# Edge pass of a graph attention layer: scores from PSUM, weights in PSUM, broadcast local numbers, later VectorE stages

## What was changed

- The local numbers are stored once instead of in three forms, and loaded by a DMA that broadcasts them to all 128 partitions, two groups at a time. ScalarE makes `hotT` from them in two passes; the spreading matmul is gone.
- ScalarE no longer rectifies. VectorE reads `p_row` in two halves and takes the maximum with 0 and the multiplication in one instruction; the slope's factor goes into `attb` once.
- The sum of the rows' linear part and the logarithm (`put_linear`) moves from VectorE to ScalarE, one instruction per item.
- The exponential is written twice, to SBUF for the weights' own column and to PSUM (`p_weights`) for the weighting.
- The marks are spread one kind at a time into one PSUM region, and ScalarE copies all three to SBUF (before: one).
- VectorE's weighting lags by 12 groups instead of 10, TensorE's gain by 13 instead of 12, VectorE's adds by 14 instead of 11, the sweeps by 2 and 3 instead of 1 and 2, and VectorE's stages stand in another order.

```diff
-WEIGH, SUM = 10, 12
+WEIGH, SUM = 12, 13
...
 def load_locals(g):
-    if g.c % TURN == 0:
...
+    if g.c % 2 == 0:
+        r = g.slot(4)
+        wait(sp, parted, g.n - 2)
+        sp.dma_start(locals_[:, r:r + 2, :].rearrange("p a e -> p (a e)"),
+                     flat_locals[bass.ds(g.n * (G * P), 2 * G * P)].partition_broadcast(P)
+                     ).then_inc(locals_in[r // 2], 16)
...
-def scale(g):
+def scale(n):
+    def stage(g):
+        wait(v, summed, 2 * g.n + n + 1)
+        wait(v, scored, g.n - 1)
+        nc.vector.scalar_tensor_tensor(L[:, g.slot(2), PAIR * n:PAIR * (n + 1), :, 0:C],
+                                       p_row[:, n, :].rearrange("p (m h c) -> p m h c", h=H, c=C), 0.0,
+                                       attb[:, :].rearrange("p (h c) -> p h c", c=C).unsqueeze(1)
+                                       .to_broadcast([P, PAIR, H, C]), ALU.max, ALU.mult).then_inc(rectified, 1)
+    return stage
...
 nc.vector.tensor_tensor(
     W[:, g.slot(2), :, :, 0:C],
     rows[:, g.slot(RINGS), :, 0:D].rearrange("p n (h c) -> p n h c", c=C),
-    weights[:, parity(g), at:at + G, :].unsqueeze(3).to_broadcast([P, G, H, C]),
+    p_weights[:, parity(g), at * H:(at + G) * H].rearrange("p (n h) -> p n h", h=H)
+    .unsqueeze(3).to_broadcast([P, G, H, C]),
     ALU.mult).then_inc(weighed, 1)
...
-pipeline(v, GROUPS, [(0, scale), (0, put_linear), (0, set_open), (1 - SUM, add(0)), (-1, sweep), (0, score),
-                     (-2, bind), (-1, sweep_back), (-2, carry_over), (TURN - 1, list_ahead), (0, empty),
-                     (-2, raise_first), (-2, raise_last), (-2, shift), (-1, set_ends), (-WEIGH, weigh),
-                     (1 - SUM, add(1))], 2 * TURN)
+pipeline(v, GROUPS, [(-SUM - 1, add(0)), (-SUM - 1, add(1)), (0, scale(0)), (-2, set_open), (-WEIGH, weigh),
+                     (0, scale(1)), (-2, sweep), (-3, bind), (0, score), (-3, carry_over), (-2, sweep_back),
+                     (-3, raise_first), (-3, raise_last), (-3, shift), (-2, set_ends),
+                     (TURN - 1, list_ahead), (0, empty)], 2 * TURN)
...
-def rectify(n):
...
+def put_linear(g):
+    r = g.slot(RING)
+    wait(act, gathered[r], (g.turn(RING) + 1) * (16 * G))
+    wait(act, scored, g.n - 1)
+    for n in range(G):
+        last = nc.scalar.activation(L[:, g.slot(2), n, :, C:C + 1].rearrange("p h a -> p (h a)"),
+                                    rows[:, g.slot(RINGS), n, D:DL], ACT.Identity,
+                                    bias=s["logw"][:, bass.ds(g.n * G + n, 1)])
+    last.then_inc(linear, 1)
+
+def part(g):
+    wait(act, locals_in[g.slot(4) // 2], (g.turn(4) + 1) * 16)
+    wait(act, hot, g.n)
+    nc.scalar.activation(apart[:, :], locals_[:, g.slot(4), :], ACT.Abs, bias=s["iota_column"][:, 0:1],
+                         scale=-1.0).then_inc(parted, 1)
...
-    nc.tensor.matmul(p_local[:, :], s["one_row"][:, g.c % TURN, :], locals_[:, parity(g), :],
-                     start=True, stop=True).then_inc(locals_spread, 1)
```

More of the change, by code:

```diff
@@ L45 @@
 TURN = CHUNK // G
-KINDS = 3
 MARKS = 3
@@ L142, in build @@
             marks=dram("item_marks", (MARKS * QI * P, P), BF16),
-            local=dram("item_locals", (KINDS * QI * P, P), BF16),
+            local=dram("item_locals", (QI * P, P), BF16),
             node_tile=dram("item_node_tile", (QI * P, 1), I32),
@@ L150, in build @@
         s = dict(
-            ident=keep("ident", [P, P]), identb=keep("identb", [P, P], BF16),
+            ident=keep("ident", [P, P]),
             iota=keep("iota_row", [P, P]), ones=keep("ones_row", [1, P]),
@@ L154, in build @@
             own_block=keep("own_block", [P, BLOCKS]), to_blocks=keep("to_blocks", [BLOCKS, P]),
-            onward=keep("onward", [P, 2, BLOCKS]), one_row=keep("one_row", [KINDS * TURN, TURN, P], BF16),
+            onward=keep("onward", [P, 2, BLOCKS]),
             to_blocks16=keep("to_blocks16", [BLOCKS, P], BF16), less_one=keep("less_one", [H, H]),
@@ L258, in schedule @@
     keys_back, floored, logged = sem("keys_back"), sem("weights_floored"), sem("weights_logged")
-    local_kept, squaring = sem("local_kept"), sem("pool_squares")
+    local_kept = sem("local_kept")
     weights_done, breaks_done, edge_keys_in = sem("weights_done"), sem("breaks_done"), sem("edge_keys_in")
@@ L290, in schedule @@
         edge_keys = sb("edge_keys", [P, 2, QI])
-        local16 = sb("local16", [P, KINDS, QI, P], BF16)
-        rounded, squared = sb("rounded", [P, QI, P]), sb("squared", [P, QI, P])
+        local16 = sb("local16", [P, QI, P], BF16)
         no_weight = sb("no_weight", [P, QI, P])
@@ L314, in _ @@
                         ).then_inc(gathered[i], 16)
-                step = Chain(pool, squaring)
                 pool.wait_ge(local_done, 1)
[L318 to L323, removed]
+                nc.gpsimd.tensor_copy(local16[:, :, :], local[:, :, :]).then_inc(local_kept, 1)
             @block.sync
@@ L357, in _ @@
                 sp.wait_ge(local_kept, 1)
-                for kind in range(KINDS):
-                    sp.dma_start(d["local"][kind * QI * P:(kind + 1) * QI * P, :].rearrange("(q p) e -> p q e", p=P),
-                                 local16[:, kind, :, :]).then_inc(stored, 16)
+                sp.dma_start(d["local"].rearrange("(q p) e -> p q e", p=P), local16[:, :, :]).then_inc(stored, 16)
                 for kind in range(MARKS):
@@ L364, in _ @@
                                  marks[:, kind, :, :]).then_inc(stored, 16)
-                sp.wait_ge(stored, 16 * (3 + KINDS + MARKS))
+                sp.wait_ge(stored, 16 * (4 + MARKS))
                 sp.wait_ge(row_in, 16)
@@ L647, in edges @@
     locals_in, marks_in = [sem(f"g_locals_in{i}") for i in range(2)], [sem(f"g_marks_in{i}") for i in range(2)]
-    marks_spread = sem("g_marks_spread")
-    locals_spread, hot = sem("g_locals_spread"), sem("g_hot")
+    marks_spread, marks_kept = sem("g_marks_spread"), sem("g_marks_kept")
+    parted, hot = sem("g_parted"), sem("g_hot")
     summed, rectified, linear = sem("g_summed"), sem("g_rectified"), sem("g_linear")
-    scaled, scored = sem("g_scaled"), sem("g_scored")
-    turned, breaks_kept, swept = sem("g_turned"), sem("g_breaks_kept"), sem("g_swept")
+    scored = sem("g_scored")
+    turned, swept = sem("g_turned"), sem("g_swept")
     ends_set, ends_spread, bounded, carried = sem("g_ends_set"), sem("g_ends_spread"), sem("g_bounded"), sem("g_carried")
@@ L669, in edges @@
         rights = sb("rights", [P, 2, G // PAIR, 2 * D], F32R)
-        locals_ = sb("locals", [KINDS * TURN, 2, G * P], BF16)
+        locals_ = sb("locals", [P, 4, G * P], BF16)
+        apart = sb("apart", [P, G * P])
         hotT = sb("hotT", [P, 2, G, P], F32R)
@@ L675, in edges @@
         R = sb("R", [P, SPAN + 1])
+        M = sb("M", [P, 2, SPAN])
         F, K = sb("F", [P, 2, SPAN]), sb("K", [P, SPAN])
@@ L686, in edges @@
         far0, hot0, low = sb("far0", [H, P]), sb("hot0", [H, P]), sb("low", [H, H])
-        above, unit = sb("above", [P, 1]), sb("unit", [P, 1])
+        unit = sb("unit", [P, 1])
         weights = sb("weights", [P, 2, CHUNK, H])
@@ L695, in edges @@
         p_back = pb("p_back", [P, 512])
-        p_local = pb("p_local", [P, G * P])
-        p_mark = pb("p_mark", [P, 2, SPAN])
-        A, p_breaks = p_turn[:, 0:SPAN], p_back[:, SPAN:2 * SPAN]
+        p_weights = pb("p_weights", [P, 2, 512])
+        A, p_marks = p_turn[:, 0:SPAN], p_back[:, SPAN:2 * SPAN]
         p_ends = p_turn[:, SPAN:SPAN + 1 + 2 * BLOCKS]
@@ L764, in load_chunk @@
                         r = parity(g)
-                        wait(sp, marks_spread, k - 1)
+                        wait(sp, marks_spread, MARKS * (k - 1))
                         for kind in range(MARKS):
@@ L778, in _ @@
                              allow_slow_non_contiguous=True).then_inc(firsts_in, 16)
-                pipeline(sp, GROUPS, [(1, load_rights), (TURN, load_locals), (4, load_chunk)], 2 * TURN)
+                pipeline(sp, GROUPS, [(1, load_rights), (4, load_locals), (6, load_chunk)], 2 * TURN)
             @block.vector
@@ L785, in _ @@
                 nc.vector.memset(R[:, SPAN:SPAN + 1], 0.0)
-                v.wait_ge(cleared, 3)
+                nc.vector.tensor_scalar(attb[:, :], attb[:, :], 1.0 - SLOPE, None, ALU.mult).then_inc(matched, 1)
+                v.wait_ge(cleared, 2)
                 def list_sources(g):
@@ L800, in empty, with score @@
                         nc.vector.memset(acc[:, g.n * 10:(g.n + 1) * 10, :, :], 0.0).then_inc(emptied, 1)
-                def scale(g):
-                    wait(v, rectified, 2 * g.n + 2)
[L804 to L816, removed]
+                def scale(n):
[7 more added lines that the diff above has]
+                    return stage
+                def score(g):
+                    wait(v, rectified, 2 * g.n + 2)
                     wait(v, linear, g.n + 1)
@@ L827, in sweep @@
                         wait(v, turned, k + 1)
```

(90 more changed lines are left out.)

39 lines of the change are left out of this document (5 added, 34 removed).

## The program it belongs to

```python
N, E, D, H, C = 6250, 100000, 256, 8, 32
x_l = (x @ W_l + b_l).reshape(n, H, C)
x_r = (x @ W_r + b_r).reshape(n, H, C)
x_j = x_l[src]
g = leaky_relu(x_r[dst] + x_j, 0.2)
alpha = einsum('ehc,hc->eh', g, att) + log(edge_attr)[:, None]
amax = segment_max(alpha, dst)
ex = exp(alpha - amax[dst])
denom = segment_sum(ex, dst)
out = segment_sum(x_j * (ex / denom[dst])[..., None], dst) + bias
```

## Where the time went without the edit

| | |
|---|---|
| time, median of 3 runs | 2493.82 us (2482.12 to 2500.72) |
| profiled execution | 2500.04 us, span 2498.3 us, mean granted clock 0.892 |
| TensorE busy | 1906.9 us (76%) |
| VectorE busy | 1528.6 us (61%) |
| GpSimd busy | 1383.4 us (55%) |
| ScalarE busy | 1074.1 us (43%) |
| 600 to 1500 us (edge pass): gathers issued | 509, 560.9 us busy |
| 1200 to 1500 us: TensorE, VectorE, GpSimd, ScalarE busy | 241.8, 211.0, 189.0, 169.5 us |

### One profiled run, no edit

How to read it: one execution, slowest core, us unless ns; L and a number is a source line. 1 busy time by engine, 2 the same in 40 slices (tenths; PEclk the granted TensorE clock), 3 DMA queues, 4 the chain that set the end, 5 groups by cost and what they waited for, 6 DMA issues and landing times. The chain is left out here.

```text
span 2498.3 us, 41065 instructions
## 1 busy us (share of the span) xinstructions
PE 1906.9 (76%) x9699; PEld 1555.2 (62%) x9700; DVE 1528.6 (61%) x2834; ACT 1074.1 (43%) x2788; POOL 1383.4 (55%) x1370
## 2 busy tenths in 40 slices
PE   0198457888787888787787888788975889999980
PEld 0076345666566666665666666666754879999970
DVE  3765446666666667675667667666867753333334
ACT  0111135555555555564555555555654413323320
POOL 0466736656565666666567566656714365555530
PEclk9998679889898889899999899988986589999995
DMA  4266544545454455554455455545526312222218
GB/s 139 46 227 222 152 124 146 153 143 159 139 155 146 144 154 164 150 159 146 145 165 159 139 159 156 148 150 156 172 68 209 134 56 72 70 69 72 70 53 307
DMA packets 207957, 349.38 MB, mean 140 GB/s; under 512 B 46824, under 2 KB 106096, under 8 KB 207616
## 3 DMA queue, kind: packets, MB, share of 16 engines
q0 software_dynamic: 53760, 150.08, 21.7%
q1 hardware_dynamic: 133096, 177.36, 21.5%
q10 hardware_dynamic: 20936, 20.41, 2.3%
HBM read 292.88 MB, written 56.04 MB: 140 GB/s over the span
## 5 line engine op out<-in xcount | busy, mean ns | idle before, releaser
L733 POOL DMA_INDIRECT rows<-left_rows,idx x896 | 989.3, 1104 | 604.2 <-issue 562.3
L1123 PE MATMUL p_gain<-W,hots 128*128 128x264 f32 x1792 | 541.5, 430 | 240.5 <-ACT W L1026 137.5
L1055 PE MATMUL p_row<-rights,hotT 128*128 128x256 f32 x1792 | 558.6, 395 | 96.2 <-ACT hotT L966 54.7
L1057 PE MATMUL p_row<-rows,ident 128*128 128x256 f32 x1792 | 579.7, 407 | 0.0
L1123 PEld LDWEIGHTS p_gain<-W,hots 128*128 128x128 f32 x1792 | 351.7, 207 | 344.8 <-issue 227.6
L958 ACT ACTIVATE L<-p_row 128x512 f32<-128x512 f32 x448 | 265.9, 594 | 694.4 <-PE p_row L1057 330.5
L1055 PEld LDWEIGHTS p_row<-rights,hotT 128*128 128x128 f32 x1792 | 362.4, 208 | 178.9 <-issue 91.9
L923 DVE TENSOR_TENSOR acc<-acc,p_gain 128x264 f32 x448 | 190.3, 425 | 384.7 <-PE p_gain L1123 172.9
L805 DVE TENSOR_TENSOR L<-L,attb 128x1024 f32<-128x1024 f32 x224 | 272.9, 1218 | 94.3 <-issue 66.6
L1015 ACT ACTIVATE far<-iota_row,dl 128x128 f32<-128x128 f32 x896 | 305.0, 392 | 0.0
L1057 PEld LDWEIGHTS p_row<-rows,ident 128*128 128x128 f32 x1792 | 300.5, 206 | 0.0
(11 more groups left out here) (250 smaller groups left out, 1838.2 us busy)
## 6 DMA issues: line engine op xcount, KB each, us to landing
rights<-right_rows SPq DMA_DIRECT2D x448, 256.0 KB
rows<-left_rows,idx POOLq DMA_INDIRECT x896
right_rows<-p_parts SPq DMA_DIRECT2D x50, 256.0 KB, 2.0
c_rows<-results SPq DMA_DIRECT2D x12, 1024.0 KB, 13.4
w<-in_L_ffn_W SPq DMA_DIRECT2D x16, 512.0 KB, 6.4
left_rows<-p_y SPq DMA_DIRECT2D x50, 132.0 KB, 1.9
kept_rows<-X ACTq DMA_DIRECT2D x50, 128.0 KB, 2.0
X<-kept_rows SPq DMA_DIRECT2D x7, 896.0 KB, 10.0
```

Of the source, the lines that this page charges most:

```text
L733: nc.gpsimd.indirect_dma_start(out=rows[:, g.slot(RINGS), n, :], out_offset=None, in_=d["left"][:, :], in_offset=bass.IndirectOffsetOnAxis ...
L1055: nc.tensor.matmul(to, hotT[:, g.slot(2), i, :], rights[:, g.slot(2), n, part * D:(part + 1) * D], start=(part == 0), stop=False)
L1057: last = nc.tensor.matmul(to, s["ident"][:, :], rows[:, g.slot(RINGS), i, 0:D], start=False, stop=True)
L1123: last = nc.tensor.matmul(p_gain[:, n, 0:D + H], hots[:, g.slot(2), i, :], W[:, g.slot(2), i, :, :].rearrange("p h c -> p (h c)"), start=( ...
```

## Timing with the edit

Run time went up by 9.2%.

The kernel after takes 2719.81 us (median of 10 runs, 2698.84 to 2743.87), the kernel before in the same comparison 2485.0 us. The ratio is 1.092, 95% interval 1.0878 to 1.0962: slower by 9%. The forecast was 2285 us. Some executions of a kernel run slower than its others, and the ratios here compare fast executions alone, so a ratio can differ by some tenths of a per cent, once by 0.9%, from the quotient of the two medians. The profiled execution of the kernel after took 2663.34 us, somewhat less than its median, so absolute sums from its trace come out lower than the timed loss.

A forecast was written before the change was run, and what follows sets the result against it. GpSimd was taken to set most of the time: 80 us of gathers, the pause (90 us together) and 7 us of buffer waits make 97 us per body; 16 us saved over 14 bodies, slightly discounted, gave 2285 us, range 2200 to 2400.

The forecast's parts named there:

- GpSimd sets most of it: Loop body of 16 groups, 113 us: 64 gathers need 90 us, one pause 9.35 us, about 14 us waiting for free buffers.
- The gather's price: GpSimd's gathers: about 0.95 us each alone, so 64 x 1.25 = 80 us per body, 90 us with the pause.
- Why the gathers got shorter: Gathers beside VectorE's multiplies: 1.92 us with two SBUF operands, about 0.95 us alone; the change gives both multiplies a PSUM operand.
- The later stages take VectorE's adds off TensorE's current round, so fewer waits chain: VectorE's adds against TensorE's round: with fewer chained waits, 7 us of buffer waits are kept per body of 97 us.
- The durations: Per group: VectorE about 4.9 us, ScalarE 5.0 with chunk work, TensorE's round 4.96 to about 4.3; VectorE's 512-element scale 0.75 us.
- The way to slower that was named: Gathers and broadcast: if every pause reaches TensorE, a body takes 118 us, the kernel 2565 us; slower by over 1% 0.05.
- The lead: Gathers ahead of their use: weighting at 12 instead of 10 groups leaves them 3 groups of lead instead of 5.

## Afterwards

### Why the prediction was wrong

**The main cause.** The change ties TensorE to VectorE once per group, with no slack. VectorE's adds moved to the head of its round, 14 groups back, and TensorE's gain, 13 groups back, writes the PSUM bank that the add of the same round has to empty (the gain has two banks, one for each half of a group). That closes a ring: gain, second half of the sum, VectorE's scale, score, next add, next gain. In calm stretches a turn takes 5.06 us, hardly more than the 4.96 us of a calm round before. What costs time is that the ring takes in VectorE's extra work on a chunk's groups and every pause of either engine: the mean group went from 7.1 to 7.9 us, and between 700 and 1600 us the gain waited 184.6 us for the add, where it waited 10.6 us before. In 100.1 of the 184.6 us VectorE had itself just waited for a completion that came late by the record (the last section), and passed that wait on. With these lags and this order of VectorE's stages alone in the old kernel the time rose by 6.6%, to 2657.84 us, and the gain waited 207.4 us for the add, with hardly a late completion (4.0 us). With the gain given four banks instead of two and the second exponential left out, on top of the changed kernel with its weights read from SBUF, the idle time before the gain fell from 237.2 to 0.2 us and the time from 2615.84 to 2494.91 us. So of the loss of 9.2% some 4.6 points are the gain's bank (with the second exponential, 5.3 us of 900 us of ScalarE's time, in them); reading the weights from PSUM is another 3.4 (1.092 to 1.058 with them read from SBUF); 1.2 points stay over the old kernel (1.0121, interval 1.0025 to 1.0217). The shares depend on the order in which things are undone: in the changed kernel, moving the adds alone to 13 groups back, behind the scale and the score, gave back 2.4%.

**"GpSimd sets most of it": wrong, and the step that made the forecast gain.** The forecast multiplied 64 gathers by 1.25 us (0.95 and the 0.30 to the next) and added GpSimd's pause and some waits for buffers, 97 us for a body of 16 groups that took 113; it took 126.3. The gather's price was right: 947 ns where about 0.95 us was said, from 1111. But GpSimd's idle time rose from 333.0 to 470.4 us of 900, the kernel with the weights read from SBUF has slower gathers (986 ns) and is 3% faster, and that with four banks has slower ones still (1009 ns) and is faster again. Gathers back to back looked like a bound in the old trace; they can be read as GpSimd catching up after pauses, for it was busy only 567.26 us of 900. An engine that catches up in one stretch and stands still in the next is held by whoever frees its buffers.

**Why the gathers got shorter: right.** A multiply with both operands in SBUF lengthened the gather beside it (1.92 us), and with one operand in PSUM nearly all gathers take 0.94 to 0.95 us. The Trainium skill, GPSIMD Engine Reference, section Specifications, says the same: GpSimd's SBUF interfaces are shared with VectorE, with contention from VectorE instructions that have two SBUF inputs. The trace agrees: the mean gather takes 947 against 1111 ns, and 986 ns with the weighting alone back on two SBUF operands.

**"The later stages take VectorE's adds off TensorE's current round, so fewer waits chain": wrong.** This was the step that failed. Before, VectorE's add sat idle 223.7 us of 900, most of it for TensorE, and the gain waited 10.6 us for the add. That idle time was the slack: VectorE waited for a gain of TensorE's next round, so TensorE ran ahead and was not held by the adds. After, the roles are exchanged: TensorE's gain waits 184.6 us for the add, so more waits chain and not fewer. The forecast summed each engine's work per group (all but TensorE near 5 us) and never followed a PSUM bank from its writer to its reader and back to the next write.

**The durations.** VectorE's scale of 512 elements was put at 0.75 us and took 0.688. VectorE's work per group was put at 4.9 us and came to 4.9 (558.51 us over 113 groups), ScalarE's was put at 5.0 us and came to 4.4 (499.69 us). TensorE's was to fall by the spread of the local numbers, from 4.96 to 4.3 us in calm rounds. The spread went, yet TensorE's busy time per group did not fall: 5.71 us before (730.39 us over 128 groups), 5.77 after (652.22 us over 113), as its matmuls took longer in the mean (448 ns instead of 428 for the gain). None of these sums set the time.

**The way to slower that was named** was the shorter lead of the gathers and the broadcast's 128 KB per group, with 2565 us. The lead is not it: TensorE's sum waits 5.5 us of 900, all of it for VectorE and none for a gather. With the broadcast cut to 16 partitions the kernel took 2653.0 us, ratio 1.0718 against 1.092, so the broadcast is about a fifth of the loss; by the two intervals it is some 1 to 3 of the 9.2 points. The forecast gave slower a chance of 5%, and had no ring among its ways to it.

**Why the lags could not simply stay.** With the lags and the order of the old kernel the changed one took 2866.45 us, 16% over the old: TensorE's sum then waits 238.0 us of 900 for VectorE's scale. ScalarE's rectify into the two-slot `L` had emptied the sum's bank early. The change took this buffer away and moved the adds, which shifted the ring from the sum's bank to the gain's. With four banks for the gain part of it shifts back: the sum then waits 107.9 us for the scale. The spread and the rectify were saved at the price of the distance between the engines.

**The clock** made it somewhat worse: TensorE's granted clock was 0.91 before and 0.87 after in the same stretch. After the 7.11 us wait at 1198.84 us a pair of sum matmuls takes 1.05 us (start 1202.48) where it takes 0.59 in calm stretches, which fits the lower of its two levels (1.2 instead of 2.4 GHz). It is no main cause: with the later stages alone in the old kernel the granted clock was 0.92 and the loss 6.6%.

**What stays open** is through what reading the weights from PSUM costs 3.4 points. VectorE's weighting takes as long with either source (1211 and 1216 ns), and the second exponential is there in both kernels. With the weights read from SBUF the granted clock was 0.89 instead of 0.87 and VectorE's scale waited 92.5 us for late completions instead of 121.1, in one profiled execution of each; whether these are causes or signs of it no run shows.

### What to carry to other kernels

Before moving a stage of a software pipeline, follow each PSUM bank round its ring: who writes it, who empties it, and what stands between the emptying and the next write in the reader's own list of stages. The ring's turn bounds the round even when every engine's sum of work is below it, and each pause of one engine passes to the other unless the ring has a round of slack. A wait of the cheap engine for the busy one can be the slack that the kernel lives on, and a faster gather or transfer is worth nothing until a row shows somebody waiting for it.

### What the runs showed of the hardware

TensorE's completions are at times seen late, in both kernels: VectorE or ScalarE starts some us after the record of the matmul that it waits for has ended. The kernel after around 1123 to 1130 us, timeline:

```profile
1122.46 0.59 PE L1048 MATMUL p_row<-rows,ident 128*128 128x256 f32 x2
...
1127.28 0.95 POOL L712 DMA_INDIRECT rows<-left_rows,idx  x1 [0.30 <-issue]
1129.88 0.69 DVE L784 SCALAR_TENSOR_TENSOR L<-p_row,attb 128x512 f32<-128x512 f32 x1 [7.12 <-remote]
1129.88 0.72 ACT L950 ACTIVATE hotT<-apart,unit 128x512 fp32r<-128x512 f32 x1 [5.28 <-remote]
1130.02 0.86 SPq L727 DMA_DIRECT2D rights<-right_rows  x2
```

By its record the sum ends at 1123.05 us, yet VectorE, ScalarE and the load that wait for it start together at 1129.88 and 1130.02, 6.8 us later. In the profile such waits appear with the releaser "remote": ScalarE's rectify 140.0 us of 900 before, VectorE's scale 121.1 us after and 122.0 us with four banks, but only 4.0 us with the later stages alone in the old kernel and none that is listed with the old lags in the changed one. The Trainium skill, Perfetto Trace Analysis, section Tensor Engine Instruction, says that a matmul's end in a profile is an estimate from the instruction's size, while the semaphore moves only when PSUM has acknowledged the write. That fits ends that look too early. What delays a completion by 6.8 us no run here isolated. Such waits are as large with four banks as in the kernel after, so the four banks did not remove them; what they changed is that the gain no longer waits behind them.
